# Attention logits with the heads in two row halves of 64 partitions, and two tiles per softmax operation

## What was changed

The heads are put into two groups of eight slots. Slot h of k_spread now holds head h in partitions 0 to 63 and head h+8 in partitions 64 to 127. A sequence's logits take two matmuls of 64 rows and 256 columns, one for each half, whose results go to two PSUM banks side by side. ScalarE writes three slots and GpSimd five. The two banks together hold the logits of two tiles, so the row maximum, the shift, the exponential and the transpose are each issued once for two tiles, 1024 columns wide, and there is one such bank pair. The orders of the work in a step are rewritten on all engines, and the loops over steps 1 to 4 are unrolled.

```diff
-        k_spread = [sb(f"k_spread{u}", [P, HEADS, ST_TOKENS]) for u in range(2)]
+        k_spread = [sb(f"k_spread{u}", [P, SLOTS, ST_TOKENS]) for u in range(2)]
-        bank_log = [pb(f"bank_log{u}", 512) for u in range(2)]
+        bank_log = pb("bank_log", 1024)
...
+            def shift(m, pair):            # VectorE
+                n = PAIRS * m + pair
+                src = bank_log[:, :].rearrange("p (h k) -> p h k", k=SEQ)
+                dve.wait_ge(s_log, n + 1)
+                nc.vector.tensor_reduce(neg_max[pair][:, :], src, axis=AX_X, op=ALU.max,
                                         negate=True).then_inc(s_max, 1)
...
+                nc.vector.transpose(eT[pair][:, :], expd[pair][:, :]).then_inc(s_eT, 1)
...
             def body(m, behind, ahead2, ahead3):   # VectorE
                 shift(m, 0)
-                transpose_exp(m, 0)
-                shift(m, 1)
                 if behind:
                     divide(m - 1, 1)
                     transpose_y(m - 1)
-                transpose_exp(m, 1)
-                shift(m, 2)
+                transpose_exp(m, 0)
+                shift(m, 1)
                 if ahead3:
                     modulate(m + 3)
+                transpose_exp(m, 1)
+                divide(m, 0)
+                if behind:
+                    residual(m - 1)
                 if ahead2:
                     rotate_cos(m + 2)
-                transpose_exp(m, 2)
-                shift(m, 3)
-                if ahead2:
                     rotate_sin(m + 2)
-                if behind:
-                    residual(m - 1)
-                divide(m, 0)
-                transpose_exp(m, 3)
...
-            with dve.Fori(0, 2) as i:
-                for u in range(2):
-                    body(2 * i + 1 + u, True, True, True)
+            for m in range(1, STEPS - 3):
+                body(m, True, True, True)
...
-                for h in range(ACT_HEADS + 1, HEADS):
+                for h in range(ACT_SLOTS, SLOTS):      # GpSimd, 5 of 8
...
+                for h in range(ACT_SLOTS):             # ScalarE, 3 of 8
...
             def body(m, u, reuse, ahead3):   # ScalarE
                 exponentiate(m, 0)
-                evict_qkT(m + 1, 1 - u, reuse)
                 if ahead3:
                     normalise(m + 3)
+                evict_qkT(m + 1, 1 - u, reuse)
+                spread(m + 1, 1 - u)
                 exponentiate(m, 1)
-                spread(m + 1, 1 - u, 0, 2)
                 place_v(m + 1, 1 - u, reuse)
-                exponentiate(m, 2)
-                spread(m + 1, 1 - u, 2, ACT_HEADS)
-                exponentiate(m, 3)
...
+            def logits(m, u, pair):          # TensorE
+                n = PAIRS * m + pair
...
+                pe.wait_ge(s_shift, n)
+                for i in range(2):
+                    for b in range(TILE_BATCHES):
+                        c = P * (2 * pair + i) + SEQ * b
+                        for r in range(GROUPS):
+                            rows = slice(ROWS * r, ROWS * (r + 1))
+                            at = 512 * r + SLOTS * SEQ * i
+                            last = nc.tensor.matmul(bank_log[SEQ * b:SEQ * (b + 1), at:at + SLOTS * SEQ],
+                                                    qT[u][rows, c:c + SEQ], k_spread[u][rows, :, c:c + SEQ],
+                                                    start=True, stop=True)
                 last.then_inc(s_log, 1)
...
             def body(m, u, behind, ahead1, ahead2, ahead3):   # TensorE
+                if behind:
+                    weigh(m - 1, 1 - u, 2)
+                    weigh(m - 1, 1 - u, 3)
                 logits(m, u, 1)
+                if ahead3:
+                    transpose_norm(m + 3)
                 if ahead1:
                     transpose_qk(m + 1)
+                weigh(m, u, 0)
+                weigh(m, u, 1)
                 if behind:
-                    weigh(m - 1, 1 - u, 3)
-                logits(m, u, 2)
-                if ahead3:
-                    transpose_norm(m + 3, behind)
-                weigh(m, u, 0)
+                    project_out(m - 1, ahead3)
                 if ahead2:
                     project_qk(m + 2, u)
-                logits(m, u, 3)
-                weigh(m, u, 1)
-                if ahead2:
                     project_v(m + 2, u)
-                if behind:
-                    project_out(m - 1, ahead3)
                 if ahead1:
                     logits(m + 1, 1 - u, 0)
-                weigh(m, u, 2)
```

More of the change, by code:

```diff
@@ L45 @@
 V_BLOCK = HEADS * V_COLS
-ACT_HEADS = 7
+GROUPS = 2
+SLOTS = HEADS // GROUPS
+ROWS = P // GROUPS
+PAIRS = ST // 2
+PAIR_COLS = 2 * HEADS * SEQ
+ACT_SLOTS = 3
 def build(nc, x, cond, w_scale, w_offset, wqk, wv, wo, ln_scale, w1, w2, rope, head_mask, identity, out):
@@ L74, in build @@
         rope_sb = sb("rope_sb", [P, 2, HEAD_DIM])
-        mask_sb = sb("mask_sb", [P, HEADS])
+        mask_sb = sb("mask_sb", [P, SLOTS])
         ident = sb("ident", [P, P])
@@ L98, in build @@
         kT = sb("kT", [P, ST_TOKENS])
-        k_spread = [sb(f"k_spread{u}", [P, HEADS, ST_TOKENS]) for u in range(2)]
+        k_spread = [sb(f"k_spread{u}", [P, SLOTS, ST_TOKENS]) for u in range(2)]
         v_diag = [sb(f"v_diag{u}", [P, ST, TILE_BATCHES, HEADS, V_COLS]) for u in range(2)]
[L101 to L104, removed]
+        neg_max = [sb(f"neg_max{u}", [P, 2 * HEADS]) for u in range(2)]
+        shifted = [sb(f"shifted{u}", [P, PAIR_COLS]) for u in range(2)]
+        expd = [sb(f"expd{u}", [P, PAIR_COLS]) for u in range(2)]
+        eT = [sb(f"eT{u}", [P, PAIR_COLS]) for u in range(2)]
         recip = sb("recip", [P, ST * HEADS])
@@ L113, in build @@
         bank_qk = pb("bank_qk", 1024)
-        bank_log = [pb(f"bank_log{u}", 512) for u in range(2)]
+        bank_log = pb("bank_log", 1024)
         bank_pv = [pb(f"bank_pv{u}", 512) for u in range(2)]
-        hidden_bank = [bank_qk[:, 0:512], bank_qk[:, 512:1024], bank_log[0][:, :], bank_log[1][:, :]]
+        hidden_bank = [bank_qk[:, 0:512], bank_qk[:, 512:1024], bank_log[:, 0:512], bank_log[:, 512:1024]]
         s_x_first = sem("x_first")
@@ L251, in rotate_sin, with transpose_exp @@
                                         ALU.mult).then_inc(s_rope, 1)
[L253 to L257, removed]
-                                        negate=True).then_inc(s_max, 1)
[L259 to L265, removed]
-                                        ALU.add).then_inc(s_shift, 1)
[L268 to L275, removed]
+            def shift(m, pair):
[3 more added lines that the diff above has]
+                nc.vector.tensor_reduce(neg_max[pair][:, :], src, axis=AX_X, op=ALU.max,
+                                        negate=True).then_inc(s_max, 1)
+                if not (isinstance(m, int) and n == 0):
+                    dve.wait_ge(s_exp, n - 1)
+                dve.wait_ge(s_max, n + 1)
+                nc.vector.tensor_tensor(shifted[pair][:, :].rearrange("p (h k) -> p h k", k=SEQ), src,
+                                        neg_max[pair][:, :].unsqueeze(2).to_broadcast([P, 2 * HEADS, SEQ]),
+                                        ALU.add).then_inc(s_shift, 1)
+            def transpose_exp(m, pair):
+                n = PAIRS * m + pair
+                dve.wait_ge(s_exp, n + 1)
+                if not (isinstance(m, int) and n == 0):
+                    dve.wait_ge(s_pv, ST * m + 2 * pair - 2)
+                nc.vector.transpose(eT[pair][:, :], expd[pair][:, :]).then_inc(s_eT, 1)
             def divide(m, pair):
@@ L458, in spread @@
                 if reuse:
-                    pool.wait_ge(s_log, ST * (m - 1))
-                nc.gpsimd.tensor_tensor(k_spread[u][:, ACT_HEADS, :], kT[:, :],
-                                        mask_sb[:, ACT_HEADS:ACT_HEADS + 1].to_broadcast([P, ST_TOKENS]), ALU.mult)
-                for h in range(ACT_HEADS + 1, HEADS):
+                    pool.wait_ge(s_log, PAIRS * (m - 1))
+                for h in range(ACT_SLOTS, SLOTS):
                     last = nc.gpsimd.tensor_scalar(k_spread[u][:, h, :], kT[:, :], mask_sb[:, h:h + 1], 0.0,
@@ L489, in _ @@
             add_offset(3, 1, True)
-            with pool.Fori(0, 2) as i:
-                for u in range(2):
-                    body(2 * i + 1 + u, 1 - u, True, True, True)
+            for m in range(1, STEPS - 3):
+                body(m, m % 2, True, True, True)
             body(STEPS - 3, 1, True, True, False)
@@ L526, in evict_qkT @@
                 if reuse:
-                    act.wait_ge(s_log, ST * (m - 1))
+                    act.wait_ge(s_log, PAIRS * (m - 1))
                 nc.scalar.activation(qT[u][:, :], bank_qk[:, 0:512], ACT.Copy,
@@ L532, in evict_qkT, with spread, exponentiate @@
                 nc.scalar.activation(kT[:, :], bank_qk[:, 512:1024], ACT.Copy).then_inc(s_kT, 1)
[L534 to L537, removed]
+            def spread(m, u):
+                act.wait_ge(s_kT, m + 1)
```

(54 more changed lines are left out.)

## The program it belongs to

```python
scale, offset = t_emb @ w_scale, t_emb @ w_offset
h = layer_norm(x) * scale + offset
q, k, v = heads(h @ wq / sqrt(d)), heads(h @ wk), heads(h @ wv)   # 16 heads of 8
q, k = rotary_pos_emb(q), rotary_pos_emb(k)
a = softmax(einsum('bhik,bhjk->bhij', q, k))
y = einsum('bhij,bhjv->bhiv', a, v)
x = x + y.reshape(b, l, d) @ wo
h2 = layer_norm(x, mlp_ln_scale)
return x + gelu(h2 @ w1) @ w2
```

## The kernel as it stood

| | |
|---|---|
| median of 3 runs | 232.54 us |
| span of the profiled execution | 231.1 us |
| busy: PE, DVE, ACT, POOL | 168.1, 143.8, 118.4, 99.5 us |
| last attention residual (L298) starts | 157.2 us |
| 60 us from 80 to 140 us, row-max (L257) | mean 653 ns, 128x512 |
| the same, key slots on ACT (L538) and POOL (L463) | mean 707 and 700 ns |
| the same, first POOL slot (L460) | mean 1041 ns |
| logits of one tile (L655), from 88.79 us | 1.06 us for 8 records |
| PE records of the transposed norm (L616), from 100.36 us | 0.66 us |
| eviction of qT and kT (L528, L532), from 97.70 us | 0.60 and 0.59 us |
| granted PE clock, 50-70, 70-90, 90-110, 110-130 us | 0.99, 0.91, 0.91, 1.00 |

### Its profile

One profiled execution on the slowest core, in us unless ns is written; L12 is line 12 of the kernel. 1 busy time (PEld: TensorE's weight loads), 2 busy tenths in 40 slices (PEclk: granted clock), 3 DMA queues, 4 the chain that ended last, 5 costly groups with the idle time before them and its releaser, 6 DMA issues.

```text
span 231.1 us, 5153 instructions
## 1 busy us (share of the span) xinstructions
PE 168.1 (73%) x1925; PEld 110.4 (48%) x1925; DVE 143.8 (62%) x362; ACT 118.4 (51%) x210; POOL 99.5 (43%) x118
## 2 busy tenths in 40 slices
PE   0472774876778959769876638522789999999993
PEld 0262642534435537355443323321337668866793
DVE  2448864898987979898899866865631442151111
ACT  2206746939949579498394791210444533354220
POOL 8018899946659458484594730002212221120000
PEclk9997589979997999988999956955579999999999
DMA  5770000000000000000000000000000110111103
GB/s 127 209 212 1 0 0 3 0 4 0 4 0 4 3 0 0 0 0 0 0 3 0 4 0 3 3 0 1 0 0 3 45 45 0 48 45 45 39 6 91
DMA packets 7793, 5.49 MB, mean 24 GB/s; under 512 B 736, under 2 KB 6752, under 8 KB 7776
## 3 DMA queue, kind: packets, MB, share of 16 engines
q1 hardware_dynamic: 7776, 5.26, 8.3%
HBM read 3.16 MB, written 2.10 MB: 23 GB/s over the span
## 4 chain that ended last, share of the span: by engine, by line
PE 37%; DVE 18%; POOL 15%; issue 12%; ACT 9%; DMA 4%; SPq 2%; DVEq 0%; ACTq 0%; POOLq 0%
PE bank_pv L762 12%; PE bank_qk L753 7%; POOL k_spread L463 7%; PE bank_log L753 6%; POOL qk_rot L454 5%; DMA x_sb<-x_in 4%; ACT k_spread L538 4%; DVE eT L275 4%; PE bank_log L655 3%; DVE neg_max L257 3%; DVE shifted L264 3%; ACT v_diag L519 2%; PE bank_qk L640 2%; PE bank_pv L677 2%; PE bank_t L746 2%
## 5 line engine op out<-in xcount | busy, mean ns | idle before, releaser
L655 PE MATMUL bank_log<-k_spread,qT 128*32 128x512 f32 x256 | 37.5, 658 | 13.9 <-ACT k_spread L538 7.7
L463 POOL TENSOR_SCALAR k_spread<-kT,mask_sb 128x512 f32<-128x512 f32 x64 | 43.1, 700 | 0.0
L549 ACT ACTIVATE expd<-shifted 128x512 f32<-128x512 f32 x32 | 20.0, 626 | 38.0 <-DVE shifted L264 34.2
L538 ACT ACTIVATE k_spread<-kT,mask_sb 128x512 f32<-128x512 f32 x56 | 35.7, 708 | 0.0
L275 DVE STREAM_TRANSPOSE eT<-expd 128x512 f32<-128x512 f32 x32 | 22.4, 699 | 12.7 <-PE bank_pv L677 6.5
L762 PE MATMUL bank_pv<-w_sb,gelu 128*128 128x128 f32 x256 | 29.7, 275 | 0.0
L762 PEld LDWEIGHTS bank_pv<-w_sb,gelu 128*128 128x128 f32 x256 | 29.2, 192 | 0.5 <-issue 0.5
L398 DVE TENSOR_TENSOR x_sb<-bank_pv,x_sb 128x512 f32 (+1 forms) x8 | 5.5, 692 | 37.8 <-PE bank_pv L762 37.8
L436 POOL TENSOR_TENSOR veps<-mv,eps_sb 128x4 f32<-128x4 f32 x8 | 1.6, 205 | 59.1 <-DVE mv L378 59.1
L677 PEld LDWEIGHTS bank_pv<-v_diag,eT 128*32 128x32 f32 x1024 | 14.7, 118 | 23.5 <-issue 15.5
L454 POOL TENSOR_TENSOR qk_rot<-rope_a,rope_b 128x1024 f32<-128x1024 f32 x8 | 18.9, 2362 | 15.6 <-DVE rope_b L249 15.6
(11 more groups left out here) (55 smaller groups left out, 235.7 us busy)
## 6 DMA issues: line engine op xcount, KB each, us to landing
block_out<-x_sb SPq DMA_DIRECT2D x8, 256.0 KB, 2.3
w_sb<-w_in SPq DMA_DIRECT2D x2, 256.0 KB, 6.8
x_sb<-x_in SPq DMA_DIRECT2D x1, 256.0 KB, 2.8
wqk_sb<-wqk_in SPq DMA_DIRECT2D x1, 128.0 KB, 2.4
ident<-identity_in SPq DMA_DIRECT2D x1, 64.0 KB, 2.4
cond_sb<-cond_in SPq DMA_DIRECT2D x1, 64.0 KB, 2.3
wsc_sb<-w_scale_in SPq DMA_DIRECT2D x1, 64.0 KB, 2.2
wof_sb<-w_offset_in SPq DMA_DIRECT2D x1, 64.0 KB, 2.7
```

What stands on the lines that cost most here:

```text
L463: last = nc.gpsimd.tensor_scalar(k_spread[u][:, h, :], kT[:, :], mask_sb[:, h:h + 1], 0.0, ALU.mult, ALU.add)
L538: last = nc.scalar.activation(k_spread[u][:, h, :], kT[:, :], ACT.Copy, scale=mask_sb[:, h:h + 1])
L655: last = nc.tensor.matmul(bank_log[t % 2][SEQ * b:SEQ * (b + 1), :], qT[u][:, c:c + SEQ], k_spread[u][:, :, c:c + SEQ], start=True, stop=True)
```

## A guess before measuring

VectorE was taken to bound attention before, a chain of about 17.2 us a step after. Losses of 12, 1 and 1 us against gains were netted at +2 to +7 us: 236.5 us, range 231.5 to 242.5, slower 0.74.

## Timing with the edit

Slower: a run takes 2.1% more time than it did.

The changed kernel takes 236.44 us (median of 4 runs, 235.92 to 236.96) against 232.38 us (median of 4 runs, 231.75 to 232.81): a ratio of 1.0207, 95% interval 1.0156 to 1.0258. It is slower by 4.1 us. The profiled execution has a span of 235.1 us.

A forecast was written before the change was run, and what follows sets the result against it.

The forecast's parts named there:

- its terms: Whole kernel: five full steps lose 12 us, first shift and step without normalisation about 1 each; gains about 2 each, 3 to 4.
- a full step would take about 17.2 us: Attention steps: chain from the end of the first shift, links plus some ten handoffs of 0.1, about 17.2 us a step.
- the better of the two cases: Logits of the next pair in a step's chain, put at 1.1 to 2.1 us; 1.1 is the lower end.
- the transposes, priced at 0.7 and 1.1 us: Links of a step's chain: transposes of the normalised rows 0.7 us, q/k transposes 1.1 us.
- VectorE would idle some 3 us before the second transpose: Within each step's chain of 17.2 us, VectorE was to stand idle some 3 us before its second transpose.
- logits of the second pair wait for the first shift: Attention step: with one bank pair, the second pair's logits cannot start until the first is shifted; no separate size given.
- full steps lose about 2.4 us each, 12 us: Five full attention steps, set against steps of 14.8 us before, lose about 2.4 us each, 12 us.
- the first shift would end 1 us later: Start of the attention stage: the first shift was to end about 1 us later than before.
- the step without normalisation would lose 1 us: The attention step that has no normalisation was to lose about 1 us.
- the last two steps would gain 4 us: Last two attention steps: less in the chain and 1024-wide operations gain about 2 us each, tail of the last pair included.
- the tail 3 to 4 us more: End of attention: a step's first shift ends with two tiles done, giving back another 3 to 4 us.
- every engine would do less: Each step: VectorE saves about 1 us; ScalarE and GpSimd, writing half the slots, nearly 3 us less each.

## Review

### Why the prediction came out right, and what in it did not

The forecast was 236.5 us, about 4 us slower; measured 236.44 against 232.38 us. The direction and the mechanism held: a step becomes one chain. That the forecast came within 0.1 us is luck: its terms add up to +6 to +7 us (12 + 1 + 1 lost, 4 and 3 to 4 gained), it was put 2 to 3 us below that without a reason, and several terms were off and cancelled.

The main cause of the loss is ScalarE's order, which made each full step one chain: first exponential, normalisation, transposes, evictions, slots, second exponential, and from there two arms, VectorE's rest of the step and the placement of v with the next projection and logits behind it. The five full steps, 0 to 4, took 85.62 us instead of 77.42, 8.20 us more; the start and the last two steps gave back 4.85 us. With the placement of v and the second exponential put ahead of the evictions on ScalarE, and nothing else, steps 1 to 4 fell from 67.71 to 59.32 us and the kernel took 227.95 us (ratio to before 0.980, 0.975 to 0.984), although TensorE still ran the transposes of queries and keys in 1.91 us, at half its clock.

The low clock is part of what that chain cost. It made the two sets of transposes 1.28 us longer in a step (3.03 instead of 1.75 us), an estimated 6.4 us over five full steps. With TensorE's idle time filled by repeated matmuls and the order left as changed, the kernel took 230.62 us (0.991, 0.987 to 0.994), and the kernel before filled likewise took 230.14 us (0.992, 0.989 to 0.996): in total, the 4 us are gone with both filled. This is not shown step by step. In the one traced execution of the changed kernel with filler, of 233.83 us, the step that kept the full clock took 15.42 instead of 17.91 us, while steps 1 to 4, where the clock fell later, took 16.62 to 17.05 us; the kernel before with filler took 14.62 to 14.86 us for them. By estimate a step of the changed kernel at full clock would take 15.65 us (16.93 less 1.28), still about 1 us more than the 14.6 us of the kernel before, and the totals meet because the changed kernel gains 4.85 us at the start and the end. The two remedies don't add: both moves with the filler took 228.85 us (0.984, 0.976 to 0.992).

Point by point:

- That a full step would take about 17.2 us: the five took 17.12 on the mean (85.62 / 5), and steps 1 to 4 16.93 (67.71 / 4). The size is right, but not its parts. The logits of a pair took 1.1 us, the better of the two cases; the transposes, priced at 0.7 and 1.1 us from steps at full clock, took 1.11 and 1.92; and of the two arms behind the second exponential, the one over the placement of v, which the sum followed, ended 0.3 us before the arm over VectorE's own work. The step of the prediction that failed here is the price of the transposes: the low clock that the new order brought is not in it.
- That VectorE would idle some 3 us before the second transpose: 3.95 us. To take this wait for what a step costs would be wrong: with the second exponential alone put ahead of the slots, that wait fell to 1.97 us and the kernel still took 236.51 us, since the next logits then came late.
- That logits of the second pair wait for the first shift: true, and free. They ended 1.36 us before VectorE came to them.
- That full steps lose about 2.4 us each, 12 us: the first full step lost 1.13 us and the next four 7.07, together 8.2 us. The mis-sized term is the step of before, taken as 14.8 us over all eight steps: step 0 took 16.78 us, and steps 1 to 4 took 15.16 on the mean, since the clock fell in two of them (with the filler, which kept it up, the kernel before took 14.69).
- That the first shift would end 1 us later: it ended at 35.27 instead of 35.10 us. The first row maximum started 0.82 us earlier, and the wider pair took that back.
- That the step without normalisation would lose 1 us: 0.59 us.
- That the last two steps would gain 4 us and the tail 3 to 4 us more: together 4.03 us (1.56 and 2.47). That is the first of the two terms; the second, which the prediction added for two tiles being done at a step's first shift, did not show. In the sum it offset a loss that had been put too high.
- That every engine would do less: VectorE 0.9 us a step (143.8 to 136.5 us over eight), ScalarE 2.7, GpSimd 3.1, as forecast. The full steps got longer all the same, since the engines waited for the chain.
- The unrolled loops, of which nothing was said, cost nothing: the kernel before with its loops written out stood at 1.0009 (0.9966 to 1.0052).

What stays open: why the clock fell in some stretches and not in others was not settled. The profiled execution of the filled kernel, one of 233.83 us, kept the clock over the transposes and lost it later, over the projection of v; that the executions near 230 us kept it there is not shown, and their mean granted clock (0.901 to 0.925, against 0.904) does not say it. The new orders on VectorE and TensorE, the wide operations and the row halves were not run each alone.

### What to carry to other kernels

Less work on every engine can make a pipelined kernel slower, if fewer and larger operations lay one engine's queue across the next step's chain: write the chain of one step down, link by link, before counting busy time. Where two arms close within a fraction of a microsecond, a change to one shows nothing; move both. Price the matmuls of a new order at the granted clock that its own idle stretches will leave it, and try a filler of repeated matmuls as a cheap test of whether the clock matters, reading in the trace where the low clock went.

### What the runs showed of the hardware

Matmuls on the two halves of 64 rows ran side by side: 32 records of 64 rows by 32 columns, 256 wide, took 1.10 us for two tiles, while 8 records on all 128 rows, 512 wide, took 1.06 us for one. The Trainium skill, TensorE: Matmul & The Clock Gate, section "Part 3: Packing small matmuls — row/col tiling", says that small matmuls placed in different tiles of the array run concurrently. With tiles of 64 rows this trace agrees: at the pace of before, four matmuls of 512 columns in 1.06 us, the 16 matmuls of 256 columns that took 1.10 us would have taken 2.1 us.

TensorE's clock fell to half in an idle stretch of 1.53 us that followed 2.20 us of idling and 1.10 us of work (the changed kernel, at about 89 us), and held in the filled kernel where the idle stretches were 1.39 and 0.67 us around 1.96 us of work. The length of one idle stretch does not tell the two apart: in the kernel before the clock held over 1.89 us ahead of the transposes of the normalised rows at 85.91 us, and fell behind 1.76 us ahead of the same transposes at 69.95 us.
